# A cast of indices moved to ScalarE, and a sum of eight one-hot products as three additions

**Profiler page.** How to read it: one execution, slowest core, us unless ns; L and a number is a source line. 1 busy time by engine, 2 the same in 40 slices (tenths; PEclk the granted TensorE clock), 3 DMA queues, 4 the chain that set the end, 5 groups by cost and what they waited for, 6 DMA issues and landing times.

```text
span 248.4 us, 5749 instructions
## 1 busy us (share of the span) xinstructions
PE 224.1 (90%) x2372; PEld 196.9 (79%) x2372; DVE 186.2 (75%) x478; ACT 80.4 (32%) x150; POOL 64.5 (26%) x78
## 2 busy tenths in 40 slices
PE   0897977589887999999999999989999999999995
PEld 0797655478764699999998999868878889888895
DVE  0928379777887449999989999988999888865710
ACT  3801108253466452424234643640000122512000
POOL 5004209114334796416153450050000000000000
DMA  7980000050001318261125340300000000000000
GB/s 243 389 286 3 0 0 1 3 169 23 22 20 39 93 42 269 75 203 51 45 60 194 90 166 3 93 8 3 0 24 0 3 21 3 3 21 3 1 21 16
DMA packets 14810, 16.80 MB, mean 68 GB/s; under 512 B 848, under 2 KB 13248, under 8 KB 14784
## 3 DMA queue, kind: packets, MB, share of 16 engines
q1 hardware_dynamic: 13776, 15.44, 19.4%
q10 hardware_dynamic: 1008, 0.99, 1.3%
HBM read 15.22 MB, written 1.21 MB: 66 GB/s over the span
## 4 chain that ended last, share of the span: by engine, by line
PE 49%; DVE 42%; issue 3%; ACT 2%; ACTq 1%; POOL 1%; DVEq 0%
PE ps L1264 18%; DVE topi L798 5%; PE ps L993 4%; DVE top L795 4%; PE ps L1068 3%; PE ps L1289 3%; PE ps L1266 3%; DVE big L661 3%; PE ps L1267 2%; PE ps L1268 2%; DVE pick L835 2%; PE ps L1235 2%; DVE big L943 2%; PE ps L1141 2%; PE ps L1018 2%
## 5 line engine op out<-in xcount | busy, mean ns | idle before, releaser
L1264 PE MATMUL ps<-ue,big 128*128 128x256 f32 x192 | 44.5, 385 | 1.1 <-DVE big L943 1.1
L1264 PEld LDWEIGHTS ps<-ue,big 128*128 128x128 f32 x192 | 35.5, 190 | 6.3 <-issue 1.5
L1209 PE MATMUL ps<-hn_hi,de_hi 128*128 128x296 f32 x128 | 38.8, 303 | 0.5 <-DVE actT L850 0.5
L1209 PE MATMUL ps<-hn_lo,de_hi 128*128 128x296 f32 x128 | 38.5, 301 | 0.0
L1209 PE MATMUL ps<-hn_hi,de_lo 128*128 128x296 f32 x128 | 38.3, 299 | 0.0
L572 ACT ACTIVATE big<-ps 128x592 f32<-128x592 f32 x32 | 21.1, 665 | 39.7 <-PE ps L1209 39.7
L943 DVE TENSOR_TENSOR big<-ps,big 128x1024 f32<-128x1024 f32 (+1 forms) x19 | 22.7, 1197 | 4.9 <-PE ps L1289 3.4
L1209 PEld LDWEIGHTS ps<-hn_hi,de_hi 128*128 128x128 f32 x128 | 24.1, 188 | 2.4 <-issue 1.3
L1209 PEld LDWEIGHTS ps<-hn_hi,de_lo 128*128 128x128 f32 x128 | 24.2, 189 | 0.0
L1209 PEld LDWEIGHTS ps<-hn_lo,de_hi 128*128 128x128 f32 x128 | 24.1, 188 | 0.0
L589 ACT CAST sil_r<-big 128x512 fp32r<-128x512 f32 (+1 forms) x11 | 6.6, 600 | 52.9 <-DVE big L943 52.9
(11 more groups left out here) (153 smaller groups left out, 484.4 us busy)
## 6 DMA issues: line engine op xcount, KB each, us to landing
de<-in_down_t SPq DMA_DIRECT2D x16, 256.0 KB, 2.9
ue<-in_up_e SPq DMA_DIRECT2D x4, 1024.0 KB, 5.8
big<-in_patches SPq DMA_DIRECT2D x6, 296.0 KB, 5.0
big<-in_w_tok ACTq DMA_DIRECT2D x6, 128.0 KB, 5.2
big<-in_w_qkv SPq DMA_DIRECT2D x1, 768.0 KB, 8.4
h_scratch<-big SPq DMA_DIRECT2D x5, 111.0 KB
downT<-in_wdown_t SPq DMA_DIRECT2D x1, 512.0 KB, 8.6
slots<-in_gate_t SPq DMA_DIRECT2D x1, 512.0 KB, 3.9
```

Source lines behind the costliest of these rows:

```text
L1209: last = mm(ps[:, dense_bank(e) + a, 0:HALF], half[:, (e // 2) % SPLITS, k, own], src[:, k, a * HALF:(a + 1) * HALF], start=(n == 0), stop ...
L1264: last = mm(acc, sil[:, e, own], ue[:, e, :], start=False, stop=(e == EX - 1))
```

**Starting point.**

| what | before |
|---|---|
| time, median of 3 runs | 252.03 us (250.37 to 252.23) |
| span of the profiled execution | 248.4 us |
| TensorE matmul busy | 224.1 us (90%) |
| VectorE busy | 186.2 us (75%) |
| ScalarE busy | 80.4 us (32%) |
| GpSimd busy | 64.5 us (26%) |
| chain of waits, by engine | TensorE 49%, VectorE 42%, issue 3%, ScalarE 2% |

**Reference program.**

```python
sx, ix = jax.lax.top_k(sim[0], k)
sy, iy = jax.lax.top_k(sim[1], k)
all_scores = (sx[..., :, None] + sy[..., None, :]).reshape(b, t, h, k * k)
all_idx = (ix[..., :, None] * nk + iy[..., None, :]).reshape(b, t, h, k * k)
scores, pos = jax.lax.top_k(all_scores, k)
indices = jnp.take_along_axis(all_idx, pos, axis=-1)
de = down_embed[indices]
ue = up_embed[indices]
ew = jnp.einsum('btd,bthkd->bthk', hidden_states, de)
ew = jax.nn.silu(ew) * jax.nn.softmax(scores, axis=-1)
experts_states = jnp.einsum('bthk,bthkd->btd', ew, ue)
mlp = jax.nn.silu(hidden_states @ w_gate.T) * (hidden_states @ w_up.T) @ w_down.T
return mlp + experts_states
```

**Modification.** The cast of the chosen key indices (`topi`, integers) into half floats (`topf`, each value twice) leaves `best_pairs` on VectorE and becomes the function `chosen` on ScalarE, called ahead of the activation of dense blocks 4, 8, 12, 16 and 24, which for the first four is directly behind a gate's activation. A semaphore counts the casts; VectorE waits on it ahead of the product with `topf`, and ahead of the next tile's search for keys. In `places`, the reduction over the eight one-hot products of each lookup becomes three additions, of 4, 2 and 1 rows of 64 half floats; the first two write half floats back in place.

```diff
+CHOSEN_AT = (4, 8, 12, 16, 24)
...
+            def chosen(j):
+
+                act.wait_ge(sim_read, 2 * (j + 1))
+                nc.scalar.copy(topf[:, :, :, :], topi[:, :, :, :].rearrange("p s h i -> p i (s h)").unsqueeze(3)
+                               .broadcast_to([128, TOPK, 2 * FH, 2])).then_inc(topf_ready, 1)
+
             e = 0
             act.wait_ge(st_h, 16 * NG)
             for j, seg in enumerate(SEGS):
                 for i in range(seg):
+                    if e in CHOSEN_AT:
+                        chosen(CHOSEN_AT.index(e))
                     if e == EXP_AT:
...
             def best_keys(j, p):

                 dve.wait_ge(pe_sim, j + 1)
+                if p == 0 and j >= 1:
+                    dve.wait_ge(topf_ready, j)
...
             def best_pairs(j):

                 behind()
-                chain(nc.vector.tensor_copy(topf[:, :, :, :], topi[:, :, :, :].rearrange("p s h i -> p i (s h)").unsqueeze(3)
-                                            .broadcast_to([128, TOPK, 2 * FH, 2])))
...
                 one = oneh[:, :, :].rearrange("p i (g c t) -> p (i g) c t", g=2 * FH, t=2)
+                dve.wait_ge(topf_ready, j + 1)
                 chain(nc.vector.tensor_tensor(one, one, topf[:, :, :, :].rearrange("p i g t -> p (i g) t").unsqueeze(2)
                                               .broadcast_to([128, TOPK * 2 * FH, TOPK // 2, 2]), ALU.mult))
                 behind()
-                chain(nc.vector.tensor_reduce(pick[:, :, :, :].rearrange("p s h k -> p (s h k)"),
-                                              oneh[:, :, :].rearrange("p i c -> p c i"), AX.X, ALU.add))
+                chain(nc.vector.tensor_tensor(oneh[:, 0:4], oneh[:, 0:4], oneh[:, 4:8], ALU.add))
+                behind()
+                chain(nc.vector.tensor_tensor(oneh[:, 0:2], oneh[:, 0:2], oneh[:, 2:4], ALU.add))
+                behind()
+                chain(nc.vector.tensor_tensor(pick[:, :, :, :].rearrange("p s h k -> p (s h k)"),
+                                              oneh[:, 0], oneh[:, 1], ALU.add))
```

**Outcome.** Run time went down by 1.1%.

The kernel with the change takes 248.48 us (median of 13 runs, 247.9 to 251.8), the kernel before 250.37 us (13 runs, 249.41 to 252.39). Both kernels' times lie at two levels, because in some executions TensorE's granted clock drops for some microseconds ahead of the dense blocks (the profiled execution after is one of these, with a span of 250.0 us and a mean clock of 0.986), so the two medians mix the levels differently. The ratio of 0.9892 (95% interval 0.9853 to 0.9931) leaves out the five upper runs of the change but none of the six upper runs of the kernel before, and so overstates the gain; the ratios of the experiments mix the levels too.

A forecast was written before the change was run, and what follows sets the result against it. It took the picking as almost all hidden behind TensorE's dense products, though the chain of waits ran through VectorE. Gains of 0.5 and 0.9 us, 1.4 in all, from 252.0 gave 250.6 us, range 249.0 to 251.8.

The forecast's parts named there:

- The stop at the fourth gated product, put at 0.5 us: Dense part: the fourth gated product comes over 2 us earlier, so TensorE's 0.5 us wait on VectorE there goes.
- The 0.9 us at the end of the dense blocks, and no more: End of picking: VectorE's first multiply starts at 159.83, the last activation ends at 158.80, so only 0.9 us is won.
- After the dense blocks all as before: Behind VectorE's first multiply at the end of the picking: the order stays as before, adding nothing to the 1.4 us.
- VectorE thus saves 0.8 to 1.0 us a stage: Key picking: cast (0.59 us) and reduction (1.10) go, additions come (0.9 at most); 4 to 5 us over five stages.
- at most 0.9: VectorE, per stage: additions of 256, 128 and 64 columns, estimated from a 128-column half-float instruction at 0.22 us.
- 252.0 - 1.4 = 250.6 us: Whole kernel: the gains of 0.5 and 0.9 us taken from a starting time of 252.0 us.
- The way to end slower, casts on ScalarE holding up the activations: Dense blocks: each cast delays the next activation 0.6 us, TensorE waits, about 255 us; given little, slower by over 1% 0.06.

**Why the prediction was wrong in its time, and which of its steps failed.**

The forecast was 250.6 us, within 249.0 to 251.8; measured were 248.48 us, below that range. The gain was forecast at 1.4 us and came out at 1.6. What failed are the time that the gain was taken from and the saving of VectorE per stage, a stage being its work on one tile of tokens.

**The main cause.** VectorE was late for TensorE at two places, a stop at the fourth gated product and the first multiply at the end of the dense blocks, and it was late because GpSimd's instructions held its own: a cast of 0.23 us took up to 1.00 us when it began under a subtraction of GpSimd. The change takes work off VectorE and shifts the rest against those subtractions, so that both places are met in time; from the first dense product to the sum over experts the kernel got 1.76 us shorter in the traces (79.95 to 78.19 us), and 1.6 us come out in the times (249.88 to 248.26 us at full clock). With GpSimd's subtraction replaced by a shorter copy (1.31 to 0.70 us in the mean) and VectorE's program as before, this stretch got shorter by the same 1.76 us, and VectorE then even waited 2.55 us for the last activation ahead of its first multiply. So without the long holds VectorE's work as it was would not have made it late.

**The stop at the fourth gated product, put at 0.5 us: right, too small.** It went, and the first one-hot product came 0.75 us earlier. TensorE's products before, at that place:

```profile
134.11 0.30 PE L1209 MATMUL ps<-hn_hi,de_lo 128*128 128x296 f32 x1
134.87 0.40 PE L1209 MATMUL ps<-hn_hi,de_hi 128*128 128x296 f32 x1 [0.46 <-DVE actT L850]
135.11 0.30 PE L1209 MATMUL ps<-hn_lo,de_hi 128*128 128x296 f32 x1
```

The 0.46 us of idle time count from the modelled end of the last product, 0.30 us after its start, while products elsewhere follow each other every 0.14 us. From start to start the two steps here are 0.76 and 0.24 us, 0.72 more than two of 0.14.

**The 0.9 us at the end of the dense blocks, and no more: right, a little small.** The first multiply started 1.03 us behind the end of the last activation (159.83 against 158.80), and now comes 1.76 us earlier, 1.01 of it beyond the 0.75. It now waits 1.17 us for the last activation. With two of the three additions left out altogether the time was 248.32 us against 248.26: more speed on VectorE buys nothing, as the prediction said of the rest of its saving.

**After the dense blocks all as before: right.** 83.2 us from the start of the sum to the end, in both.

**"VectorE thus saves 0.8 to 1.0 us a stage": wrong, and it is the step of the mechanism that failed.** It took the cast's mean of 0.59 us for VectorE's own work. The work is 0.23 us, of which the following instruction overlaps all but about 0.15; in the second, third and fourth stages the cast took 0.86, 1.00 and 0.64 us because it began under GpSimd's subtraction and ended 0.09 to 0.10 us behind it each time. With the cast alone moved to ScalarE the next instruction waited instead, 1.29 us in place of 0.42 in the third stage, and the time moved by 0.1 us. The additions were sized rightly (at most 0.9, measured 0.81 with gaps, against 1.10 for the reduction). Certain per stage are thus 0.15 + 0.29 = 0.44 us, half of the forecast. At its first multiply VectorE was ready 1.76 + 1.17 = 2.9 us earlier, where 4 to 5 us were forecast for the five stages.

That the gain still came near the forecast was partly luck. VectorE needed to be only 1.76 us earlier, and the holds moved in its favour: the fourth gated product came 2.72 us earlier, where 4 × 0.44 = 1.8 were certain. They need not: with the additions alone 4 × 0.29 = 1.2 us were certain there, more than the stop of 0.75, and at full clock the time fell by only 0.55 us.

The Trainium skill, page "SBUF — State Buffer", section "SBUF: two separate sides", calls the pair of ports that VectorE and GpSimd share "an **exclusive lock**, not a bandwidth split": a VectorE instruction in a two-port mode, or one with two inputs in SBUF while GpSimd's reads SBUF, and a GpSimd instruction shut each other out, and whichever starts first has the pair for its whole length. The traces agree: held instructions of VectorE (casts, operations on two tiles, operations with a scalar) ended 0.03 to 0.28 us behind GpSimd's subtraction, and searches that read PSUM ran under it at their usual length (0.29 us at 105.43 us before, under the subtraction from 105.23 to 106.52).

**"252.0 - 1.4 = 250.6 us": wrong in the first number, and this put the time outside the range.** The 252.03 us were the median of three runs, and two of these were at the level of 252, where every run whose clock is known had a mean granted clock of 0.986. At a clock of 1.000 the kernel takes 249.9 us, and its profile, with a span of 248.4 us and that clock, was of such a run. 249.9 - 1.4 would have been 248.5; measured were 248.48 over all runs and 248.26 at full clock. At the upper level the sum would not have held either: there 252.2 us became 251.75, a gain of 0.5 us and not of 1.4.

**The way to end slower, casts on ScalarE holding up the activations: did not happen.** They took 0.31 us each, and the next activation still had to wait for TensorE, 0.77 us at the shortest. Nor did VectorE wait for them.

**What to carry to other kernels.**

Before counting an instruction's mean duration as a saving, compare it with its shortest instance and look at what the other engines were doing during the long ones; here it was GpSimd. If the long ones end together with another engine's instruction, removing them can hand the wait to the next instruction, and shortening the other engine's instruction can be worth more than removing work. Work hidden beside a busy TensorE pays only up to TensorE's own stops, read from start to start of the products. And before a gain is subtracted from a median of three, compare it with the span and clock of the profiled run: here times were 1.7 to 1.9 us above the spans in nearly all runs, so a span of 248.4 us goes with about 250.2 us and not with 252.03.

**What was not expected of the hardware.**

VectorE falls into step with GpSimd, whose splitting is released by TensorE once per pair of dense blocks. Before, and with only the cast moved to ScalarE, VectorE's gated products follow each other at 11.09 to 11.14 us from stage to stage where the hold falls on the same instruction (counted from the first dense product, 26.29 to 37.38 before; 14.98 to 26.12 and on to 37.22, 11.10 us, with the cast moved). TensorE's own period for a segment is the same: 6.75 us for four dense blocks, 3.28 for the gate and up products and 1.06 for the key similarities make 11.09 us. VectorE waits for none of these products there; the holds alone keep it at that pace. Where the holds are short a stage of the kernel after takes 10.06 us (13.76 to 23.82); in its next stages an operation on the chosen pairs is held in the cast's place, for 1.28 and 1.15 us, and they take 11.04 and 11.23 us. An engine with 1 us of slack a stage is thus made to run at another's pace, and the profile books that as its busy time.

The two parts also do not add: at full clock 0.1 us for the cast alone, 0.55 for the additions alone, 1.6 for both. Why the additions alone bring no more there stays open, as no trace of them at full clock was taken.
